# Move order, store order and small setup steps in an attention-plus-ternary-FFN kernel

### What is the reference?

```python
def reference(L0_attn_x, Wq, Wk, Wv, Wo, w1, b1, w2, b2):
    # x: (8, 2048, 2048); Wq, Wk, Wv, Wo: (2048, 2048); w1: (8192, 2048); w2: (2048, 8192)
    q, k, v = x @ Wq, x @ Wk, x @ Wv
    scores = einsum('bes,bfs->bef', q^T, k^T) / sqrt(64)     # features x features
    out = einsum('bef,bfs->bes', softmax(scores), v^T)
    x = layernorm(x + out^T @ Wo)
    def absmean_quant(w):
        scale = mean(abs(w))
        return sign(w) * (abs(w) >= scale * 0.7)
    h = gelu(x @ absmean_quant(w1)^T + b1)                   # erf form
    return layernorm(x + h @ absmean_quant(w2)^T + b2)
```

### Which lines change?

ScalarE's move of the transposed tile s-2 now stands ahead of the square root and the normalization of tile s, and DVE's move of tile e-1 ahead of the row maximum of tile e. On the SyncE queue the store of a ternary W2 tile comes two tiles later, so that the load of W1 tile f+2 waits only for W1 tile f to be made ternary. The two thresholds are worked out together, on two columns at a time. The bf16 identity is made by DVE from the fp32 one rather than loaded behind the second part of x, only the mirrored blocks wait for it, and the first 256 rows of x are loaded as two parts of 128.

```diff
-CHUNK = [(0, 256), (256, 256), (512, 512), (1024, 512), (1536, 512)]
+CHUNK = [(0, 128), (128, 128), (256, 256), (512, 512), (1024, 512), (1536, 512)]
...
-                if c == 1:
-                    g.dma_start(out=ident_bf[:], in_=hap(ident_in, 0, [[P, P], [1, P]])
-                                ).then_inc(id_ld, 16)
...
+            def store_w2q(i):
+                sy.wait_ge(v_q2, i + 1)
+                sy.dma_start(out=hap(w2q_h, i * P * E, [[E, P], [1, E]]),
+                             in_=w2q[i % 3][:]).then_inc(w2_st[i % 3], 16)
+
             for f in range(NF):
                 if f + 2 < NF:
                     sy.wait_ge(v_q1, f + 1)
                     sy.dma_start(out=w1f[f % 2][:],
                                  in_=hap(w1s, (f + 2) * P * E, [[E, P], [1, E]])
                                  ).then_inc(w1_ld[f % 2], 16)
-                sy.wait_ge(v_q2, f + 1)
-                sy.dma_start(out=hap(w2q_h, f * P * E, [[E, P], [1, E]]),
-                             in_=w2q[f % 3][:]).then_inc(w2_st[f % 3], 16)
+                if f >= 2:
+                    store_w2q(f - 2)
                 if f == 20:
...
+            store_w2q(NF - 2)
+            store_w2q(NF - 1)
...
-            t.wait_ge(v_c, 1)
-            t.wait_ge(id_ld, 16)
             seen = -1
+            first_mirror = True
...
+                    if first_mirror:
+                        t.wait_ge(v_c, 1)
+                        first_mirror = False
...
             v.wait_ge(b_ld, 32)
+            v.tensor_copy(ident_bf[:], ident_f[:])
...
             for e in range(NT):
+                if e >= 1:
+                    move_at(e - 1)
                 v.wait_ge(t_s, e + 1)
                 v.reduce_max(nmax[:, e:e + 1], pset(e), axis=AX)
                 v.drain()
                 v.tensor_scalar(nmax[:, e:e + 1], nmax[:, e:e + 1], -0.125, None, op0=ALU.mult
                                 ).then_inc(v_max, 1)
-                if e >= 1:
-                    move_at(e - 1)
             move_at(NT - 1)
...
-                mh, ml, ga, de, mh1, mh2, T1, r, p, th, tl, up = [
-                    thw[:, i:i + 1] for i in range(12)]
-                for j in range(2):
-                    ts1(mh, tot[:, 2 * j:2 * j + 1], INV24, ALU.mult)
...
+                ga, de, mh, ml, mh1, mh2, T1, r, p, th, tl, up = [
+                    thw[:, 2 * i:2 * i + 2] for i in range(12)]
+                ts1(mh, tot[:, 0:2], INV24, ALU.mult)
...
             for s in range(NT):
                 i = s % 2
+                if s >= 2:
+                    x2T_move(s - 2)
                 root(s)
 
                 s_.wait_ge(v_x2, s + 1)
...
-                if s >= 2:
-                    x2T_move(s - 2)
```

More of the change, by code:

```diff
@@ L120, in build_nc @@
         tot = sb("tot", [P, 4], F32)
-        thw = sb("thw", [P, 12], F32)
+        thw = sb("thw", [P, 24], F32)
         tq = sb("tq", [P, 4], F32)
@@ L179, in pnb @@
             return ps[:, o:o + 512]
-        x_ld = sems("x_ld", 5); id_ld = sem("id_ld"); wk_ld = sem("wk_ld")
+        x_ld = sems("x_ld", len(CHUNK)); wk_ld = sem("wk_ld")
         wq_ld = sems("wq_ld", NT); wv_ld = sem("wv_ld"); wo_ld = sem("wo_ld")
@@ L280, in _ @@
                          ).then_inc(b_ld, 16)
-            sy.wait_ge(x_ld[4], 16)
+            sy.wait_ge(x_ld[len(CHUNK) - 1], 16)
             for i in range(N_STAT):
@@ L614, in quant @@
             def quant(src, dst, j, done):
-                v.tensor_scalar(dst, src, tq[:, 2 * j + 1:2 * j + 2], None, op0=ALU.is_le
+                v.tensor_scalar(dst, src, tq[:, 2 + j:3 + j], None, op0=ALU.is_le
                                 ).then_inc(v_mk, 1)
@@ L619, in quant @@
                 v.wait_ge(v_mk, quant.n)
-                v.scalar_tensor_tensor(dst, src, tq[:, 2 * j:2 * j + 1], dst, op0=ALU.is_ge,
+                v.scalar_tensor_tensor(dst, src, tq[:, j:j + 1], dst, op0=ALU.is_ge,
                                        op1=ALU.subtract).then_inc(done, 1)
@@ new lines, in thresholds @@
+                ga, de, mh, ml, mh1, mh2, T1, r, p, th, tl, up = [
+                    thw[:, 2 * i:2 * i + 2] for i in range(12)]
+                ts1(mh, tot[:, 0:2], INV24, ALU.mult)
+                ts1(ml, tot[:, 2:4], INV24, ALU.mult)
+                ts1(ga, mh, 4097.0, ALU.mult)
+                tt1(de, ga, mh, ALU.subtract)
+                tt1(mh1, ga, de, ALU.subtract)
+                tt1(mh2, mh, mh1, ALU.subtract)
+                ts1(T1, mh, C_HI, ALU.mult)
+                ts1(r, mh1, CH1, ALU.mult)
@@ new lines, in thresholds @@
+                tt1(r, r, T1, ALU.subtract)
+                ts1(p, mh2, CH1, ALU.mult)
+                tt1(r, r, p, ALU.add)
+                ts1(p, mh1, CH2, ALU.mult)
+                tt1(r, r, p, ALU.add)
+                ts1(p, mh2, CH2, ALU.mult)
+                tt1(r, r, p, ALU.add)
+                ts1(p, ml, C_HI, ALU.mult)
+                tt1(r, r, p, ALU.add)
+                ts1(p, mh, C_LO, ALU.mult)
+                tt1(r, r, p, ALU.add)
+                tt1(th, T1, r, ALU.add)
@@ L686, in weight_sums @@
+                tt1(p, T1, th, ALU.subtract)
+                tt1(tl, p, r, ALU.add)
+                ts1(up, th, ULPUP, ALU.mult)
+                ts1(p, tl, 0.0, ALU.is_gt)
+                tt1(up, up, p, ALU.mult)
+                tt1(tq[:, 0:2], th, up, ALU.add)
+                ts1(tq[:, 2:4], tq[:, 0:2], -1.0, ALU.mult)
             def weight_sums():
@@ L694, in weight_sums @@
                     v.drain()
-                    v.reduce_sum(wacc[:, 2 * j:2 * j + 1], thr_hi[:], axis=AX)
-                    d = v.reduce_sum(wacc[:, 2 * j + 1:2 * j + 2], junk[:], axis=AX)
+                    v.reduce_sum(wacc[:, j:j + 1], thr_hi[:], axis=AX)
+                    d = v.reduce_sum(wacc[:, 2 + j:3 + j], junk[:], axis=AX)
                     v.drain()
```

### What did one profiled run look like?

One profiled execution on the slowest core, in us unless ns is written; L12 is line 12 of the kernel. 1 busy time (PEld: TensorE's weight loads), 2 busy tenths in 40 slices (PEclk: granted clock), 3 DMA queues, 4 the chain that ended last, 5 costly groups with the idle time before them and its releaser, 6 DMA issues.

```text
span 3547.5 us, 34342 instructions; the slowest of 8 cores (3505.6 to 3547.5 us)
## 1 busy us (share of the span) xinstructions
PE 3152.9 (89%) x14618; PEld 1424.5 (40%) x14618; DVE 1185.3 (33%) x904; ACT 542.2 (15%) x713; POOL 67.1 (2%) x130
## 2 busy tenths in 40 slices
PE   7999877799999755557999699998899999999998
PEld 4544333344444322223444244343344444444443
DVE  1111122221111423224444344444443333733326
ACT  1250122225540111111111011111100000000000
POOL 0000100000000000000000000000000000000000
PEclk9999988899999877778999899999999999999987
DMA  9691782299970533324655656555574242832312
GB/s 161 132 258 52 143 165 71 72 195 269 273 212 1 148 89 89 89 77 154 214 206 207 234 207 222 199 209 182 191 250 151 90 142 80 311 131 83 143 71 107
DMA packets 125735, 557.06 MB, mean 157 GB/s; under 512 B 11024, under 2 KB 11152, under 8 KB 97168
## 3 DMA queue, kind: packets, MB, share of 16 engines
q1 hardware_dynamic: 93616, 370.27, 33.3%
q0 software_dynamic: 18144, 117.48, 14.1%
q10 hardware_dynamic: 13824, 67.12, 4.7%
HBM read 504.53 MB, written 100.66 MB: 171 GB/s over the span
## 4 chain that ended last, share of the span: by engine, by line
PE 64%; DMA 14%; DVE 13%; issue 6%; SPq 1%; ACT 1%; DVEq 1%; ACTq 0%; POOL 0%; POOLq 0%
PE ps L549 25%; DMA w1f<-w1s 13%; PE ps L426 7%; PE ps L489 7%; PE ps L442 6%; PE ps L401 6%; PE ps L460 6%; DVE w2q L620 4%; PE ps L375 3%; DVE w1q L616 2%; DVE w2q L616 2%; PE ps L514 2%; DVE att L592 1%; DVE x2t L727 1%; DVE nmax L596 1%
## 5 line engine op out<-in xcount | busy, mean ns | idle before, releaser
L514 PE MATMUL ps<-x2T,w1q 128*128 128x512 bf16 x3968 | 878.6, 384 | 80.8 <-DVE w1q L620 80.4
L549 PE MATMUL ps<-w2g,hg 128*128 128x512 bf16 x4096 | 910.9, 387 | 0.7 <-DVE oacc L778 0.7
L514 PEld LDWEIGHTS ps<-x2T,w1q 128*128 128x128 bf16 x3968 | 389.8, 99 | 569.6 <-issue 119.8
L549 PEld LDWEIGHTS ps<-w2g,hg 128*128 128x128 bf16 x4096 | 406.9, 99 | 504.4 <-issue 88.0
L778 DVE TENSOR_TENSOR oacc<-ps,oacc 128x2048 f32<-128x2048 f32 x128 | 293.4, 2292 | 551.4 <-PE ps L549 538.9
L489 PE MATMUL ps<-msb,xfs 128*128 128x512 bf16 x1024 | 258.4, 417 | 184.4 <-ACT x2T L830 173.9
L426 PE MATMUL ps<-tsb,att 128*128 128x512 bf16 x960 | 243.0, 418 | 70.2 <-DVE att L592 70.2
L799 ACT ACTIVATE sbin<-sbin 128x1024 f32<-128x1024 f32 x256 | 269.7, 1054 | 223.3 <-DMA sbin<-w1s 121.8
L616 DVE TENSOR_SCALAR w1q<-w1f,tq 128x2048 bf16<-128x2048 f32 x64 | 82.3, 1286 | 525.8 <-DMA w1f<-w1s 515.2
L857 ACT ACTIVATE hst<-ps,b1sb 128x2048 bf16<-128x2048 f32 x64 | 125.9, 1967 | 837.7 <-PE ps L514 837.2
L489 PEld LDWEIGHTS ps<-msb,xfs 128*128 128x128 bf16 x1024 | 106.0, 105 | 330.1 <-issue 234.9
(11 more groups left out here) (70 smaller groups left out, 976.3 us busy)
## 6 DMA issues: line engine op xcount, KB each, us to landing
sbin<-w1s SPq DMA_DIRECT2D x128, 512.0 KB, 7.6
sbin<-w2t SPq DMA_DIRECT2D x128, 512.0 KB, 6.3
w1f<-w1s SPq DMA_DIRECT2D x64, 1024.0 KB, 6.9
w2f<-w2t POOLq DMA_DIRECT2D x64, 1024.0 KB, 9.6
w2g<-w2q_h SPq DMA_DIRECT2D x16, 4096.0 KB, 16.0
w2q_h<-w2q SPq DMA_DIRECT2D x64, 512.0 KB, 3.1
h_h<-hst ACTq DMA_DIRECT2D x64, 512.0 KB, 2.7
hg<-h_h SPq DMA_DIRECT2D x16, 2048.0 KB, 20.9
```

The costliest lines, as they stand in the source:

```text
L514: mm = t.matmul(pnb(f, nb), w1q[f % 4][:, k * P:k * P + P], x2T[:, k * S + nb * 512:k * S + nb * 512 + 512], start=(k == 0), stop=(k == NT ...
L549: mm = t.matmul(pnb(u, nb), hg[gi % 2][:, k * 1024 + j * P:k * 1024 + j * P + P], w2g[gi % 2][:, k * E + nb * 512:k * E + nb * 512 + 512], ...
```

### How long did it take before?

| what | us |
| --- | --- |
| time, median of 3 (lowest, highest) | 3519.25 (3512.75, 3527.25) |
| profiled execution: its own time | 3549.05 |
| its span, slowest core (core 7); fastest core | 3547.5; 3505.6 |
| PE busy | 3152.9 (89%) |
| DVE, ACT busy | 1185.3 (33%), 542.2 (15%) |
| product by Wk, 1024 matmuls of 128x512 (L401): busy | 221.2 |
| score stage, first matmul of L426 to first full stretch of L442 | 370.58 to 725.15 |
| x stage, after the product by Wo | 1160.06 to 1612.3 |
| first FFN product, first to last matmul | 1629.86 to 2622.4 |
| second FFN product, 4096 matmuls (L549): busy | 910.9 |

### What happened to the run time?

The edit saved 11.1% of the run time.

The changed kernel takes 3127.75 us (median; before, in the same comparison, 3516.0 us). The ratio is 0.889 with a 95% interval of 0.886 to 0.892. In some executions of every kernel here a group of cores was granted a lower clock than the rest (in one of the four of the changed kernel, 3471.4 us, one die was at 0.885 to 0.888); the ratios and the times further down leave these out, and the median of the other three is 3127.0.

What follows compares the result with a forecast made beforehand. The prediction took TensorE to bound the kernel. Savings of 200 (x stage), 100 (score stage), 104 (first FFN product) and 2 us (small parts) sum to 406, so 3519 becomes 3113; 12 us for the clock gives 3125, between 3090 and 3200.

Steps and rivals of the forecast that it cites:

- x stage: x stage: with the move ahead of the normalization, 13 tiles give back about 15.5 us each, 200 us.
- First FFN product: First FFN product: four W1 tiles in reserve cover DVE's slower loop and the stop at tile 20; 104 us less.
- The large loads: First FFN product: the large loads at tile 20 cost one stop of 32.5 us, which four W1 tiles in reserve cover.
- Score stage: Score stage: of 354.6 us, 100 go, 70 of them wait and the others the low clock behind it.
- The step that failed: Score stage: 16 tiles of 14.8 us need 237, with the first exponentials and the last move left as they are.
- Low clock behind each pause: x and score stages: after each gap TensorE's clock is low for a while, 0.83 granted over the x stage's start.
- Small parts: Thresholds, identity and smaller first parts of x: they act where something else ends last, 1 to 3 us.
- The gap ahead of the first FFN product: Ahead of the first FFN product: the gap of 15 us stays.
- 12 us taken back by the clock: Whole kernel: a denser kernel may meet lower granted clocks, like core 7's 0.81 near the end, more often; 12 us added.
- The way to a slower kernel: Whole kernel: without pauses, granted 0.81 to 0.88 throughout, its 3100 us would stretch to some 3550; chance of slower 0.01.

### Why was the prediction right?

Three waits of TensorE, each for something that stood too late in another queue's order, are the cause of the gain. Put back one at a time into the changed kernel they cost 207.8 us (ScalarE's move of the transposed x tile), 92 us (the W2 store ahead of the next W1 load) and 90 us (DVE's move of the transposed score tile), together 390 us; the gain was 388 us (3516.0 to 3127.75). That the two agree to 2 us is luck: by the ratios to the kernel before, each from its own comparison, the three come to 371 us of 390. With all three put back nothing was left of the gain (ratio 1.006, 0.9999 to 1.0123). They act in stages of their own and add up, to some 20 us.

- *x stage, forecast 200 us less.* Right: 202.9 us by the traces, 207.8 when the move alone was put back. Before, TensorE waited 13.3 us at 13 tiles for a move of 1.84 us whose input had been ready since the middle of the tile before; it stood behind a normalization that could only begin when that tile was done. The forecast also said that the work of DVE and ScalarE for a tile, put at 12 to 14 us, fits under TensorE's 14.7; it does, with under 2 us to spare.
- *First FFN product, forecast 992.5 to 888 us.* Right: 889.3 us, against 992.3 on the slowest core before (966.9 to 992.3 on the eight, so other cores gained less than the 103 us forecast). DVE's loop, which makes the ternary tiles, no longer waits for a load, and TensorE has no wait over the 62 tiles of its main part (856.6 us for 3968 matmuls, 0.216 each). The large loads that fill the SyncE queue for 22 us at tile 20 stop nothing now, as forecast. With the store put back the slowest core lost 30.5 us to them in one stop, another 47.9 us in short stops, and 21.1 us of clock behind both.
- *Score stage, forecast 100 us less.* A little too much: 91.7 us. The step that failed left the exponentials as they were and put ScalarE's sums of absolute weights, which ride along in this stage, at nothing. Tiles come every 14.7 us instead of 21.6, the sums ask for weights faster, and while the DMA engines are full with Wq and Wv (share 0.97 from 440 to 520 us) these weights land 27.9 us after issue instead of 17.6. The exponential stands behind the sums in ScalarE's order, and TensorE stopped twice, 14.3 us in all, with the low clock behind it. With 18 of the 256 sums moved behind the stage the kernel took 3107 us: this new wait takes back 20 us. Most of this error was hidden by luck: the forecast kept back 18 us (354.6 less 237 less 100) for the first exponentials and the last move, and these cost nothing. With the 18 sums moved the stage took 243.3 us, which is 16 tiles of 14.7 and the first 36 matmuls of the next product, so 111 us less than before.
- *Low clock behind each pause.* The prediction counted it with the waits, and that is what made the sizes right: 2.5 us for a pause of 13.3 and 2 to 3 us for one of 5. With the waits alone (324 us) the forecast would have been 3195 us.
- *Small parts, forecast 1 to 3 us.* No more than that: with them alone the ratio to before is 1.006 (0.9999 to 1.0123), and cores granted a clock of 0.950 or more took 3495.4 us in the mean against 3500.4. The thresholds take 6.9 us instead of 13.0 (1111.7 to 1118.6 and 1197.5 to 1210.6 in the timelines), ended before DVE's next tile in both, and nobody waited for their end. The first matmul comes at 10.1 instead of 20.7 us, but TensorE then waits for the second, third and fourth parts of x (2.4, 2.4 and 7.0 us), and the product by Wk starts 2 us later in the mean than before. The gap ahead of the first FFN product stayed, as forecast (18.0 and 18.7 us).
- *12 us taken back by the clock.* The sum of the parts, 3113 us, plus these 12 gave 3125 and 3127.75 was measured, but for another reason: the granted clock of the profiled execution was 0.990 to 0.991 on all eight cores, 1.00 in the dense stretches, and took nothing. The 20 us of the new wait stood in that place, and 3107 is what the kernel takes without it. The number was nearer than its terms, which is luck.
- *The way to a slower kernel,* a clock of 0.81 to 0.88 throughout because TensorE no longer rests, did not come: with TensorE busy 97% of the span instead of 89% the dense stretches of the profiled execution were granted 1.00. Its price was also added up too low: at 0.81 a matmul took 0.261 us (100 us for 383) against 0.216, which would make 3100 us some 3750; 3550 belongs to 0.87.

### What carries over to other kernels?

Where an engine both frees a buffer for the bottleneck and feeds a longer chain, put the freeing step first in its order if its input is ready earlier; the cost of the wrong order here was the wait plus the low clock of TensorE behind it, and the timeline shows both. A queue that waits for one thing holds back all that stands behind it: a store that waits for late work must not stand ahead of a load that is needed early. When a stage becomes faster, look again at what rides along in it: here side work that had fitted into 21.6 us no longer fitted into 14.7 and took back 20 us.

### What did the runs show of the hardware?

A pause of 5.0 us was enough to bring TensorE from 2.4 to 1.2 GHz. In the trace before, the granted clock is 0.50 from 426.2 to 429.2 us, right behind such a pause, and 1.00 from 429.3 to 435.0; behind a pause of 13.3 us it is 0.50 from 1349.3 to 1353.9. In these 3 to 5 us the weight loads start 0.41 to 0.43 us apart, and behind the pause of 13.3 us 32 matmuls take 9.5 us, against 7.1 once the clock is back. The Trainium skill, page "TensorE: Matmul & The Clock Gate", section "Back-to-back issue gap", gives the time between isolated matmuls of N columns as N/1.2 ns at the low level and N/2.4 + 2.5 ns at the high one, 427 and 216 ns for 512. The trace agrees, with 0.425 and 0.216 us, though these matmuls stand in an unbroken stream, for which the same section gives 131 ns; no stretch here is that fast.

Two streams of loads slow each other here though they come from different queues. The DMA view from 440 to 520 us, first of the kernel before, then of the changed one (the last two columns: size, median us to landing):

```profile
q0 software_dynamic: 1142, 8.23, 62.7%
q1 hardware_dynamic: 1633, 5.94, 27.9%
...
sbin<-w1s SPq DMA_DIRECT2D x12, 512.0 KB, 17.6
```

```profile
q0 software_dynamic: 1365, 9.13, 68.2%
q1 hardware_dynamic: 1879, 6.84, 28.9%
...
sbin<-w1s SPq DMA_DIRECT2D x12, 512.0 KB, 27.9
```

The loads of Wq and Wv (q0) take over 60% of the engines in both, and a load that needs 7.0 us in the median of the whole kernel needs 17.6 to 27.9 here. The Trainium skill, page "DMA: Bandwidth & Descriptors", section "Queues, rings and completion order", states that each engine takes turns between the queues it has work for, a packet at a time. These shares fit that. With the sums moved out of this stretch, from 440 to 480 us, SyncE's share fell from 25.7% to 18.0% and q0 moved 5.36 MB instead of 4.83; the one weight load issued between 440 and 520 us still took 27.4 us beside it. The other way round, with the loads of Wq and Wv taken away, was not run.
